# Reading the rows of a sparse expert tile one tile sooner, and ahead of the weights

## The chip, the cores and the metric

The kernel runs on one core of a Trainium2 chip. The metric is the device time of one execution in microseconds (us), lower is better; the figure quoted is the median of several runs. A profile is one further execution, taken by the hardware profiler, with a time of its own.

## What is computed

The reference is a network of four layers on x of shape (8, 512, 128), so 4096 tokens of 128 features. Each layer is an attention-like part and a feed-forward part, each followed by a residual sum and a layer norm. The change touches the feed-forward parts of the third and the fourth layer, which are mixtures of experts with the best two of eight:

```python
logits = xf @ gate_w + gate_b                 # (4096, 8)
top_w, top_i = jax.lax.top_k(logits, 2)
w = softmax(top_w)                            # weights of the two experts
for e in range(8):
    h = act(xf @ w1[e] + b1[e])               # 128 -> 512; relu in the third layer, gelu in the fourth
    out = out + combine[:, e:e+1] * (h @ w2[e] + b2[e])
out = out + gelu(xf @ ws1 + bs1) @ ws2 + bs2  # fourth layer only: a dense, shared expert
```

## The kernel before, in words

The kernel is written by hand: each of five engines has its own program, and semaphores order them. TensorE (PE) multiplies, ScalarE (ACT) and VectorE (DVE) move results out of PSUM, GpSimd (POOL) sends rows to computed addresses by indirect DMA, and SyncE (SP) issues the other DMAs. Nothing is scheduled by a planner; the order of each engine's work is the order in which its program is written. Products of float32 are made from three matmuls on a high and a low half of each operand (`product3`, L481 to L485).

The two sparse stages are one function, `sparse_ffn`. The gate has already written every token's row (128 features, its place of origin, its first expert) into a table in HBM, `slot_x`, sorted by expert. The rows of an expert are cut into tiles of 512; there are at most TILES = 23 tiles, and the program always runs all 23. A job is one tile through its expert (in the fourth layer there are JD = 8 dense jobs first, one for each chunk of 512 tokens, so 31 jobs; in the third JD = 0 and 23 jobs). For a tile t:

- SP reads the tile's rows into one of three buffers (`load_rows`, L2639 to L2645; `xs`, XB = 3) and its expert's weights into one of four (`load_expert`, L2647 to L2655; `ew`, WB = 4). Before it reads rows into a used buffer, it waits for the transposes (`xt_full`) and for the home write (`home_ready`) of tile t - 3. Before it reads weights into a used buffer, it waits until the output of tile t - 4 is staged (`y_staged`). Both addresses are loaded into registers first. These DMAs are all in SP's one program, so what waits there holds up what is written behind it.
- PE turns the rows with four transposes into the bank TX (`turn_in`, L2711), in the job before the tile's own, behind the first of four pieces `up`. DVE makes a high and a low half of TX (`lower_x`, L2883: xt_hi, xt_lo).
- In the job, PE makes four pieces of the hidden layer (`up`, banks H), ACT applies the function to each twice (h, h_hi, L2793 and L2794), DVE makes h_lo (L2957), and PE multiplies back (`down`, three pieces late, banks Y). ACT stages the output (`stage_y`, y_sb, L2783) in the following job, PE turns it (`turn_y`, TY, L2744) and DVE copies it into one of two buffers (`take_y`, ytok, L2910) two jobs after the tile's own, behind the third h_lo.
- The rows of ytok go home: DVE works out for every row the place in `token_y` (`send_home`, L2892 to L2901: home_f, then one of four buffers `home`), and POOL issues four indirect DMAs with them (L2699). `send_home(t)` waits for the rows of tile t, and, from t = 4 on, between its two instructions for the sends of tile t - 4 (L2900), which used the same buffer.

In the kernel before, DVE calls `send_home` for tile j - JD at the end of job j, and SP's order in a stage is: weights 0, 1, 2; rows 0, 1, 2; then weights 3, rows 3, weights 4, rows 4, and so on. After the last job, SP waits for all sends, and the tokens' two outputs are read back, weighted and normed, chunk by chunk.

Of the kernel before, what the change touches and what calls it, by code (L numbers as in the profile page):

```python
# [37 lines left out]
def wait(eng, sem, count):  # L38

    if isinstance(count, int) and count <= 0:  # L40
        return
    eng.wait_ge(sem, count)
# [13 lines left out]
def tile3(ap, n=NB):  # L56
    return ap.rearrange("p (j d) -> p j d", j=n)
# [25 lines left out]
TILES = (2 * NC * CH - E) // CH + E  # L83
# [2464 lines left out]
def sparse_ffn(nc, net, name, gate, first_expert, gelu, shared, last=False):  # L2548
# [5 lines left out]
    JD = shared * NC  # L2554
    JOBS = JD + TILES
    BEHIND = 3
    XB, WB = 3, 4
# [3 lines left out]
    with Layer(nc) as ctx:  # L2561
# [65 lines left out]
        def x_after(j, u):  # L2627

            t = j + 1 - JD
            return t if 0 <= t < TILES and u == (3 if t == 0 else 0) else None  # L2630
# [3 lines left out]
        with nc.Block() as block:  # L2634
            @block.sync
            def _(sp):
                if shared:
                    sp.dma_start(ew[WB - 1][:].bitcast(F32), net.split_w[first_expert + E]).then_inc(dense_loaded, 16)
                def load_rows(t):  # L2639
                    if t >= XB:  # L2640
                        sp.wait_ge(xt_full, t - XB + 1)
                        sp.wait_ge(home_ready, t - XB + 1)
                    row = sp.value_load(row_u[0:1, t:t + 1], min_val=0, max_val=E * SLOTS - CH)
                    sp.dma_start(xs[t % XB][:], net.slot_x[bass.ds(row, CH)].rearrange("(p j) d -> p j d", j=NB)
                                 ).then_inc(xs_loaded[t % XB], 16)  # L2645

                def load_expert(t):  # L2647
                    if t >= WB:
                        sp.wait_ge(y_staged, JD + t - WB + 1)
                    elif shared and t == WB - 1:  # L2650
                        sp.wait_ge(y_staged, JD)
                    e = sp.value_load(e_u[0:1, t:t + 1], min_val=0, max_val=E - 1)
                    sp.dma_start(ew[t % WB][:].bitcast(F32),
                                 net.split_w[bass.ds(e + first_expert, 1)].rearrange("a p n -> p (a n)")
                                 ).then_inc(ew_loaded[t % WB], 16)  # L2655

                sp.wait_ge(table_ready, 1)
                for t in range(WB - 1):
                    load_expert(t)
                sp.wait_ge(gate.sent, 16 * 2 * NB * NC)  # L2660
                for t in range(XB - 1):
                    load_rows(t)
                for t in range(XB - 1, TILES + XB - 1):
                    if t < TILES:
                        load_rows(t)
                    if WB - 1 <= t - XB + WB < TILES:
                        load_expert(t - XB + WB)
                for i in range(2):
                    sp.wait_ge(home_sent[i], 16 * NB * ((TILES + 1 - i) // 2))
                y3 = net.token_y.rearrange("(c j p k) d -> c p j k d", j=NB, p=P, k=2)  # L2670

                def save(c):
                    sp.wait_ge(x_ready, c + 1)
                    if last:
                        sp.dma_start(net.dram["out"][c].rearrange("(j p) d -> p j d", p=P), tile3(x_out[c % 2][:])
                                     ).then_inc(x_saved[c % 2], 16)
                    else:
                        sp.dma_start(net.x_tok[:, c, :], x_out[c % 2][:]).then_inc(x_saved[c % 2], 16)

                for c in range(NC):  # L2680
                    wait(sp, yc_read, c - 1)
                    wait(sp, second_ready, c - 1)
                    sp.dma_start(yc[c % 2][:], y3[c]).then_inc(yc_loaded[c % 2], 16)
                    if c >= 2:
                        save(c - 2)
                for c in range(NC - 2, NC):
                    save(c)
                for i in range(2):
                    sp.wait_ge(x_saved[i], 16 * NC // 2)
# [148 lines left out]
            def _(dve):  # L2838
# [44 lines left out]
                def lower_x(t, which):  # L2883
                    if which == 0:
                        dve.wait_ge(xt_full, t + 1)
                        dve.tensor_copy(xt_hi[t % 2][:], TX[:]).then_inc(xt_hi_ready, 1)
                    else:
                        dve.wait_ge(xt_hi_ready, t + 1)
                        dve.tensor_tensor(xt_lo[t % 2][:], TX[:], xt_hi[t % 2][:].bitcast(F32),
                                          ALU.subtract).then_inc(xt_lo_ready, 1)  # L2890

                def send_home(t):  # L2892
                    dve.wait_ge(xs_loaded[t % XB], 16 * (t // XB + 1))
                    wait(dve, home_ready, t)
                    dve.scalar_tensor_tensor(out=home_f[:], in0=xs[t % XB][:, :, D + 1], scalar=e_t[:, t:t + 1],
                                             in1=xs[t % XB][:, :, D], op0=ALU.not_equal, op1=ALU.add
                                             ).then_inc(home_stepped, 1)
                    dve.wait_ge(home_stepped, t + 1)
                    if t >= 4:
                        dve.wait_ge(home_sent[t % 2], 16 * NB * (t // 2 - 1))  # L2900
                    dve.tensor_tensor(home[t % 4][:], home_f[:], inv[:, t, :], ALU.max).then_inc(home_ready, 1)  # L2901

                def take_y(j):
                    t = j - JD
                    dve.wait_ge(y_turned, j + 1)
                    if t < 0:
                        dve.tensor_tensor(net.x_tok[:, j, :], TY[:], net.x_tok[:, j, :], ALU.add).then_inc(y_taken, 1)
                    else:
                        wait(dve, home_sent[t % 2], 16 * NB * (t // 2))
                        dve.tensor_copy(ytok[t % 2][:], TY[:]).then_inc(y_taken, 1)  # L2910

                def gates():
                    dve.wait_ge(g_exp, 1)
                    link(dve.tensor_scalar(s1[:], e2[:], 1.0, None, ALU.add))
                    link(dve.reciprocal(w1[:], s1[:]))
                    dve.tensor_tensor(w2[:], e2[:], w1[:], ALU.mult).then_inc(w_ready, 1)
# [34 lines left out]
                if not shared:  # L2951
                    lower_x(0, 0)
                    lower_x(0, 1)
                for j in range(JOBS):
                    for u in range(KT):
                        dve.wait_ge(h_hi_ready, j * KT + u + 1)
                        dve.tensor_tensor(h_lo[u][:], h[u][:], h_hi[u][:].bitcast(F32),  # L2957
                                          ALU.subtract).then_inc(h_lo_ready, 1)
                        if u == 2 and j >= 2:
                            take_y(j - 2)  # L2960
                        for which in range(2):
                            if u >= which and x_after(j, u - which) not in (None, 0):
                                lower_x(x_after(j, u - which), which)
                        if x_after(j, u) == 0:
                            lower_x(0, 0)
                            lower_x(0, 1)
                    if j >= JD:
                        send_home(j - JD)
                    if j == AT_GATES:
                        gates()  # L2970
                take_y(JOBS - 2)
# [183 lines left out]
```

## Time and profile before

| what | value |
|---|---|
| median of 3 runs | 2411.11 us |
| lowest, highest run | 2410.69, 2418.7 us |
| profiled execution, its own time | 2420.25 us |
| its span, first to last instruction | 2418.4 us |
| PE busy | 1941.1 us (80% of the span) |
| DVE busy | 1596.1 us (66%) |
| ACT busy | 1261.8 us (52%) |
| POOL busy | 678.9 us (28%) |
| mean granted TensorE clock | 0.906 |

How to read it: shares of busy time are means over stages with different limits. The third layer's sparse stage lies at about 1606 to 1800 us of the span, the fourth's at about 2138 to 2372 us, so what the change is worth is read from the waits in these two stretches. A PE that is busy is not PE at its peak, as matmuls are pipelined and the profile models their ends: one of 512 columns is shown with some 0.39 us, while the next may start 0.23 us after it.

### The profile page before, as it was taken

Reading aid. Unit: us, or ns where it says so; the run is one execution under the profiler, and the core shown is the slowest. Engines: PE = TensorE matmul, PEld = TensorE weight load, DVE = VectorE, ACT = ScalarE, POOL = GpSimd, SP = SyncE. Lnnn points to the kernel's source line nnn. Section 1 sums busy time; section 2 is a strip of 40 time slices with the busy share of each in tenths; the row PEclk is TensorE's granted clock in tenths of the full one; section 3 lists DMA queues with packets and bytes.
Section 4 is the critical chain, followed back from the end, with each engine's and each line's share of the span. In section 5 each row is a group of like instructions: output and inputs, shape, how many; then the busy total and the mean of one; then the engine's idle time right before and its main releaser. Section 6 shows DMA issues by size and latency. Waiting matters only on the chain. (4 is left out here: it accounts for less than half of the span.)

```text
span 2418.4 us, 38529 instructions
## 1 busy us (share of the span) xinstructions
PE 1941.1 (80%) x11700; PEld 1421.7 (59%) x11700; DVE 1596.1 (66%) x4248; ACT 1261.8 (52%) x2205; POOL 678.9 (28%) x703
## 2 busy tenths in 40 slices
PE   4999999768555999969999999929954877669990
PEld 3777777545433777746666666527742766547770
DVE  4777777479866555557777777636655766546764
ACT  3666656446333544446666666517755222158773
POOL 2000000149513544410011111125651033322663
PEclk9999999889766999979999999959976999879995
DMA  4011101033103445520011101025632000033553
GB/s 135 23 25 26 30 22 26 18 124 156 41 25 89 139 149 183 175 62 19 23 32 31 30 27 31 23 105 197 211 113 82 5 26 26 27 106 118 202 183 109
DMA packets 94094, 191.91 MB, mean 79 GB/s; under 512 B 15372, under 2 KB 54223, under 8 KB 86816
## 3 DMA queue, kind: packets, MB, share of 16 engines
q1 hardware_dynamic: 75712, 142.38, 18.3%
q0 software_dynamic: 18272, 48.21, 6.2%
q8 instruction: 52, 0.85, 0.1%
q14 instruction: 58, 0.48, 0.1%
HBM read 105.04 MB, written 57.72 MB: 67 GB/s over the span
## 5 line engine op out<-in xcount | busy, mean ns | idle before, releaser
L1043 ACT ACTIVATE L_attn_probs<-L_attn_SE 128x384 f32<-128x384 f32 (+1 forms) x640 | 335.2, 534 | 325.7 <-PE L_attn_SE L847 177.2
L1149 DVE TENSOR_REDUCE L_attn_mx<-L_attn_SM 128x1 f32<-128x256 f32 (+3 forms) x1024 | 398.8, 435 | 123.5 <-PE L_attn_SM L814 60.4
L348 POOL TENSOR_TENSOR rstd<-ve,m_half 128x4 f32<-128x4 f32 x48 | 51.9, 1081 | 1085.2 <-DVE ve L342 1085.0
L823 PE MATMUL L_attn_SE<-L_attn_qm_st,L_attn_k_head 128*128 128x256 f32 (+2 forms) x1024 | 322.2, 382 | 4.2 <-DVE L_attn_qm_st L1169 2.0
L814 PE MATMUL L_attn_SM<-L_attn_k_head,L_attn_q_st 128*128 128x256 f32 (+2 forms) x1024 | 311.8, 379 | 9.8 <-DVE L_attn_mx L1149 9.2
L2699 POOL DMA_INDIRECT token_y<-L_ffn_ytok,L_ffn_home x184 | 196.6, 1068 | 212.6 <-DVE L_ffn_ytok L2910 164.2
L2957 DVE TENSOR_TENSOR L_ffn_h_lo<-L_ffn_h,L_ffn_h_hi 128x512 fp32r<-128x512 f32 x216 | 150.4, 696 | 123.9 <-ACT L_ffn_h_hi L2794 119.6
L814 PEld LDWEIGHTS L_attn_SM<-L_attn_k_head,L_attn_q_st 128*128 128x128 f32 x1024 | 192.2, 195 | 56.0 <-DVE L_attn_mx L1149 29.5
L823 PEld LDWEIGHTS L_attn_SE<-L_attn_qm_st,L_attn_k_head 128*128 128x128 f32 x1024 | 189.1, 195 | 36.2 <-ACT L_attn_probs L1043 20.8
L2793 ACT ACTIVATE L_ffn_h<-L_ffn_H,L_ffn_ew 128x512 f32<-128x512 f32 x216 | 149.7, 693 | 107.2 <-PE L_ffn_H L485 100.3
L889 PE MATMUL L_attn_OT<-L_attn_probs,L_attn_vals 128*32 128x256 f32 (+3 forms) x2048 | 150.5, 400 | 1.3 <-ACT L_attn_probs L1043 1.2
L2794 ACT ACTIVATE L_ffn_h_hi<-L_ffn_H,L_ffn_ew 128x512 fp32r<-128x512 f32 x216 | 148.9, 689 | 0.0
L275 POOL DMA_INDIRECT slot_x<-L_ffn_g_xrow,L_ffn_g_slot x128 | 125.4, 980 | 47.3 <-issue 30.5
L1616 DVE TENSOR_TENSOR ter_h_lo<-ter_hid,ter_h_hi 128x512 fp32r<-128x512 f32 x96 | 76.5, 799 | 90.6 <-ACT ter_h_hi L1561 90.1
L2268 POOL TENSOR_TENSOR L_ffn_acc<-L_ffn_acc,L_ffn_yw 128x512 f32<-128x512 f32 x64 | 104.2, 1659 | 40.7 <-DVE L_ffn_yw L2504 40.7
L831 PE MATMUL L_attn_SM<-L_attn_masks,ident 128*128 128x512 bf16 x256 | 100.5, 393 | 17.4 <-DMA L_attn_k_head<-L_attn_k_st 7.8
L483 PE MATMUL ter_B<-ter_h_hi,ter_w_hi 128*128 128x512 f32 x256 | 104.8, 409 | 2.4 <-DVE ter_h_lo L1616 1.9
L485 PE MATMUL ter_B<-ter_h_hi,ter_w_lo 128*128 128x512 f32 x256 | 102.0, 398 | 0.0
L484 PE MATMUL ter_B<-ter_h_lo,ter_w_hi 128*128 128x512 f32 x256 | 101.9, 398 | 0.0
L842 PE MATMUL L_attn_SE<-L_attn_masks,ident 128*128 128x512 bf16 x256 | 100.0, 391 | 0.9 <-DVE L_attn_qm_st L1169 0.9
L836 PE MATMUL L_attn_SM<-L_attn_masks,ident 128*128 128x128 bf16 x512 | 96.0, 229 | 0.0
L847 PE MATMUL L_attn_SE<-L_attn_masks,ident 128*128 128x128 bf16 x512 | 95.5, 227 | 0.0
(430 smaller groups left out, 4750.6 us busy)
## 6 DMA issues: line engine op xcount, KB each, us to landing
L_ffn_ew<-split_w SPq DMA_DIRECT2D x47, 1026.5 KB, 5.4
split_w<-es_both POOLq DMA_DIRECT2D x34, 512.0 KB, 4.8
slot_x<-es_zero SPq DMA_DIRECT2D x8, 2080.0 KB, 10.6
L_attn_k_head<-L_attn_k_st SPq DMA_DIRECT2D x256, 64.0 KB, 2.0
L_ffn_wt<-L_ffn_weight_rows SPq DMA_DIRECT2D x8, 2048.0 KB, 7.1
x_tok<-x_new SPq DMA_DIRECT2D x48, 256.0 KB, 2.3
L_ffn_xs<-slot_x SPq DMA_DIRECT2D x46, 260.0 KB, 4.7
es_raw<-in_L_ffn_w POOLq DMA_DIRECT2D x34, 256.0 KB, 4.6
```

The source lines that it names most:

```text
L275: pool.indirect_dma_start(self.net.slot_x, bass.IndirectOffsetOnAxis(self.slot[:, c, i:i + 1], 0), self.xrow[:, i % NB, :], None).then_inc ...
L483: pe.matmul(out, w_hi, x_hi, start=start, stop=False)
L814: mm = pe.matmul(SM[s % 2][:, col:col + nb * P], q_st[g % 2][:, a * P:(a + 1) * P], k_head[g][:, r, b0 * P:(b0 + nb) * P], start=not windo ...
L823: mm = pe.matmul(SE[s % NSE][:, col:col + nb * P], k_head[g][:, r, a * P:(a + 1) * P], qm_st[g % 2][:, b0 * P:(b0 + nb) * P], start=not wi ...
L889: mm = pe.matmul(OT[QUAD * r:QUAD * r + QUAD, u0 * P:(u0 + nu) * P], vals[:, a, GH * g + r, :], probs[(g * N + b * GH + r) % NP][:, used:u ...
L1043: act.activation(probs[(g * N + s) % NP][:, lo:hi], SE[s % NSE][:, lo:hi], ACT.Exp).then_inc(exp_done, 1)
L1149: last = dve.tensor_reduce(mx[:, GH * g + r, a:a + 1], SM[s % 2][:, used:used + nu * P], AX.X, ALU.max)
L2268: pool.tensor_tensor(acc[:, at(c)], acc[:, at(c)], yw[k % 2][:], ALU.add).then_inc(acc_ready, 1)
L2699: pool.indirect_dma_start(net.token_y, bass.IndirectOffsetOnAxis(home[t % 4][:, j:j + 1], 0), ytok[t % 2][:, blk(j)], None, bounds_check=2 ...
L2793: act.activation(h[u][:], H[u][:], func, bias=bias)
L2794: act.activation(h_hi[u][:], H[u][:], func, bias=bias).then_inc(h_hi_ready, 1)
L2957: dve.tensor_tensor(h_lo[u][:], h[u][:], h_hi[u][:].bitcast(F32), ALU.subtract).then_inc(h_lo_ready, 1)
```

## The change

SP reads the rows of the first three tiles (all three buffers) before the loop, and then in each step the rows of a tile and after them the weights of the same tile. DVE calls `send_home` one job sooner: for tile 0 before the first job in the third layer, and for tile j + 1 - JD at the end of job j. Two lines fewer stand in SP's program, so the lines behind it have numbers lower by two.

```diff
@@ sparse_ffn, SP
                 sp.wait_ge(gate.sent, 16 * 2 * NB * NC)
-                for t in range(XB - 1):
+                for t in range(XB):
                     load_rows(t)
-                for t in range(XB - 1, TILES + XB - 1):
-                    if t < TILES:
-                        load_rows(t)
-                    if WB - 1 <= t - XB + WB < TILES:
-                        load_expert(t - XB + WB)
+                for t in range(XB, TILES):
+                    load_rows(t)
+                    load_expert(t)
@@ sparse_ffn, DVE
                 if not shared:
                     lower_x(0, 0)
                     lower_x(0, 1)
+                    send_home(0)
                 for j in range(JOBS):
...
-                    if j >= JD:
-                        send_home(j - JD)
+                    if 0 <= j + 1 - JD < TILES:
+                        send_home(j + 1 - JD)
```

SP in the third layer, from the read of rows 2 on, before. `xs` are the rows and `ew` the weights; TENSOR_LOAD and ISA load and use the registers of an address. The wait stands at the first row of a read.

```order
L2644 DMA L_ffn_xs<-slot_x 128x520
L2652 TENSOR_LOAD L_ffn_e_u
L2652 ISA x2
L2653 ISA
L2653 DMA L_ffn_ew<-split_w 128x2053
L2643 TENSOR_LOAD L_ffn_row_u
L2643 ISA x2
L2644 ISA
L2644 DMA L_ffn_xs<-slot_x 128x520
```

The same place in the changed kernel:

```order
L2644 DMA L_ffn_xs<-slot_x 128x520
L2643 TENSOR_LOAD L_ffn_row_u
L2643 ISA x2
L2644 ISA
L2644 DMA L_ffn_xs<-slot_x 128x520
L2652 TENSOR_LOAD L_ffn_e_u
L2652 ISA x2
L2653 ISA
L2653 DMA L_ffn_ew<-split_w 128x2053
```

Behind rows 2 came weights 3 and then rows 3; now rows 3 come first and weights 3 behind them, and so on with one tile each.

DVE in the third layer, from the halves of tile 0 through the first job, before. `home_f` and `home` are the two instructions of `send_home`, here for tile 0.

```order
L2886 CAST L_ffn_xt_hi<-L_ffn_TX 128x512
L2889 TENSOR_TENSOR L_ffn_xt_lo<-L_ffn_TX,L_ffn_xt_hi 128x512
L2957 TENSOR_TENSOR L_ffn_h_lo<-L_ffn_h,L_ffn_h_hi 128x512
L2886 CAST L_ffn_xt_hi<-L_ffn_TX 128x512
L2957 TENSOR_TENSOR L_ffn_h_lo<-L_ffn_h,L_ffn_h_hi 128x512
L2889 TENSOR_TENSOR L_ffn_xt_lo<-L_ffn_TX,L_ffn_xt_hi 128x512
L2957 TENSOR_TENSOR L_ffn_h_lo<-L_ffn_h,L_ffn_h_hi 128x512 x2
L2895 SCALAR_TENSOR_TENSOR L_ffn_home_f<-L_ffn_xs,L_ffn_e_t 128x4
L2901 TENSOR_TENSOR L_ffn_home<-L_ffn_home_f,L_ffn_inv 128x4
```

The same place in the changed kernel:

```order
L2884 CAST L_ffn_xt_hi<-L_ffn_TX 128x512
L2887 TENSOR_TENSOR L_ffn_xt_lo<-L_ffn_TX,L_ffn_xt_hi 128x512
L2893 SCALAR_TENSOR_TENSOR L_ffn_home_f<-L_ffn_xs,L_ffn_e_t 128x4
L2899 TENSOR_TENSOR L_ffn_home<-L_ffn_home_f,L_ffn_inv 128x4
L2956 TENSOR_TENSOR L_ffn_h_lo<-L_ffn_h,L_ffn_h_hi 128x512
L2884 CAST L_ffn_xt_hi<-L_ffn_TX 128x512
L2956 TENSOR_TENSOR L_ffn_h_lo<-L_ffn_h,L_ffn_h_hi 128x512
L2887 TENSOR_TENSOR L_ffn_xt_lo<-L_ffn_TX,L_ffn_xt_hi 128x512
L2956 TENSOR_TENSOR L_ffn_h_lo<-L_ffn_h,L_ffn_h_hi 128x512 x2
L2893 SCALAR_TENSOR_TENSOR L_ffn_home_f<-L_ffn_xs,L_ffn_e_t 128x4
L2899 TENSOR_TENSOR L_ffn_home<-L_ffn_home_f,L_ffn_inv 128x4
```

The pair for tile 0 stands ahead of the first job, and the pair at that job's end is now the one for tile 1; every later pair is likewise one job sooner.

## Rows read from the trace of the kernel before

**Rows 1.** Chain that ended last, fourth layer: start us, us, what.

```profile
2200.86 0.59 ACT L_ffn_y_sb L2783
...
2203.35 4.69 DMA L_ffn_xs<-slot_x
2208.09 0.65 PE L_ffn_TX L2715 x4
```

**Rows 2.** PE's waits, 1625 to 1800 us (third layer): total us, times, longest.

```profile
PE L_ffn_TX L2715 <- DMA L_ffn_xs<-slot_x: 9.4, 12, 1.5
PE L_ffn_TY L2744 <- DVE L_ffn_ytok L2910: 0.9, 1, 0.9
PE L_ffn_H L483 <- DVE L_ffn_xt_lo L2889: 0.6, 1, 0.6
```

**Rows 3.** PE's waits, 2190 to 2345 us (fourth layer).

```profile
PE L_ffn_TX L2715 <- DMA L_ffn_xs<-slot_x: 8.0, 10, 1.7
PE L_ffn_H L483 <- DVE L_ffn_xt_lo L2889: 3.1, 2, 2.3
PE L_ffn_Y L483 <- DVE L_ffn_h_lo L2957: 0.5, 1, 0.5
```

**Rows 4.** Timeline of SP, third layer, weight reads: start us, us of issuing, what.

```profile
1636.98 0.34 SPq L2653 DMA_DIRECT2D L_ffn_ew<-split_w  x1
...
1765.17 0.34 SPq L2653 DMA_DIRECT2D L_ffn_ew<-split_w  x1
```

**Rows 5.** Timeline of SP, fourth layer, weight reads and one row read.

```profile
2202.18 0.33 SPq L2653 DMA_DIRECT2D L_ffn_ew<-split_w  x1
2203.35 0.33 SPq L2644 DMA_DIRECT2D L_ffn_xs<-slot_x  x1
2208.66 0.33 SPq L2653 DMA_DIRECT2D L_ffn_ew<-split_w  x1
...
2216.00 0.33 SPq L2653 DMA_DIRECT2D L_ffn_ew<-split_w  x1
...
2336.88 0.33 SPq L2653 DMA_DIRECT2D L_ffn_ew<-split_w  x1
```

**Rows 6.** Chain that ended last, dense jobs of the fourth layer, 2150 to 2190 us.

```profile
2162.88 0.44 PE L_ffn_TY L2744 x4
...
2168.88 0.44 PE L_ffn_TY L2744 x4
```

**Rows 7.** Windows: busy us of PE, PEld, DVE, ACT, POOL; PEclk, DMA share, GB/s.

```profile
1636.00:1766.00 130.00, 121.14 (x589) 95.65 (x587) 89.68 (x169) 101.44 (x167) 75.75 (x70) 1.00 0.62 211
2202.00:2337.00 135.00, 126.17 (x611) 99.72 (x610) 93.42 (x174) 108.22 (x177) 73.09 (x69) 1.00 0.60 210
```

**Rows 8.** Timeline of DVE, one copy of an output and what follows it.

```profile
2271.63 0.68 DVE L2910 COPY L_ffn_ytok<-L_ffn_TY 128x512 f32<-128x512 f32 x1
...
2273.23 0.16 DVE L2901 TENSOR_TENSOR L_ffn_home<-L_ffn_home_f,L_ffn_inv 128x4 uint32<-128x4 f32 x1
2274.10 0.69 DVE L2957 TENSOR_TENSOR L_ffn_h_lo<-L_ffn_h,L_ffn_h_hi 128x512 fp32r<-128x512 f32 x1 [0.71 <-ACT L_ffn_h_hi L2794]
2274.71 0.68 DVE L2886 CAST L_ffn_xt_hi<-L_ffn_TX 128x512 fp32r<-128x512 f32 x1
```

**Rows 9.** Timeline of POOL, that tile's first and fourth send; tile 20's fourth.

```profile
2273.14 0.98 POOL L2699 DMA_INDIRECT token_y<-L_ffn_ytok,L_ffn_home  x1 [1.17 <-DVE L_ffn_ytok L2910]
...
2277.24 0.98 POOL L2699 DMA_INDIRECT token_y<-L_ffn_ytok,L_ffn_home  x1 [0.30 <-issue]
...
2359.81 0.99 POOL L2699 DMA_INDIRECT token_y<-L_ffn_ytok,L_ffn_home  x1 [0.30 <-issue]
```

**Rows 10.** Timeline of DVE, the last copy, behind the last job.

```profile
2362.15 0.69 DVE L2910 COPY L_ffn_ytok<-L_ffn_TY 128x512 f32<-128x512 f32 x1 [4.06 <-DMA token_y<-L_ffn_ytok,L_ffn_home]
```

**Rows 11.** Tile xs: its 46 reads, issue to landing.

```profile
DMA to landing us min/median/max: 2.5/4.7/6.3
```

**Rows 12.** DMA view, 2271 to 2282 us: busy tenths in 40 slices of 0.275 us.

```profile
DMA  8979996300000945379997999699965000020000
```

## The prediction

> **What bounds the kernel now.** I read the chain that ended last first, then PE's waits in the two sparse expert stages, then the times at which SP issues, then DVE and POOL. A *job* is one tile of 512 rows through an expert; E_t is the read of tile t's weights (1 MB), R_t the read of its rows (260 KB), both issued by SP. Jobs are counted from the first sparse one.
>
> In the chain, every second job of the sparse stages looks like [rows 1]: ACT writes a y_sb at 2200.86, that frees a weight buffer, SP issues E (2202.18 [rows 5]), and only behind it R (2203.35), which takes 4.69 to land and lets PE start its transposes at 2208.09. PE has been idle before them. The reader should see that R waits for nothing of its own: it stands behind E in SP's queue, and E waits for y_staged. The code says the same: R_t comes after E_t, E_t waits for the y of tile t-4, which is staged at the start of job t-2, and R_t is wanted just after the start of job t-1. That leaves about one job, less the 2.5 us from y_sb to R's issue, for 4.7 us of transfer.
>
> The sum of it is in PE's waits: 9.4 us in 12 waits in the third layer [rows 2], 8.0 us in 10 waits in the fourth [rows 3]; the weights do not occur in either list.
>
> The spacing of E's issues shows it from another side. In the third layer the 18 jobs from 1636.98 to 1765.17 take 128.19, or 7.12 each [rows 4]; in the fourth the 19 from 2202.18 to 2336.88 take 134.70, or 7.09 each. They alternate: 2202.18 to 2208.66 is 6.48, 2208.66 to 2216.00 is 7.34 [rows 5]. The short ones are PE's own pace: the dense jobs of the fourth layer, which have no TX transposes, follow each other every 6.00 (2162.88 to 2168.88), and four transposes take 0.44 [rows 6], together 6.44; I use 6.45. The granted clock is 1.00 (2.4 GHz) in both stretches already [rows 7], so nothing is to be gained or lost there by closing gaps.
>
> **The change, part by part.** No instruction is added: 46 R, 46 E and 46 pairs of home operations remain.
>
> *R a tile sooner.* SP's order becomes R_t, E_t, R_t+1, E_t+1. R_t now stands behind E_t-1, which waits for the y staged at the start of job t-3, so it goes out one whole job earlier than now, about 1.2 after that E (2202.18 to 2203.35 [rows 5]). R also needs its buffer: three buffers, freed by the transposes and the home operation of tile t-3. The latter moves from the end of DVE's job t-3 to the end of job t-4, just about when the E ahead is issued. Both parts of the change are needed for this. R then has one job (6.45) more than the 4.7 it takes, and even the slowest landing, 6.3 [rows 11], is some 4 us early. E's issue does not move: its wait is the same, and R_t ahead of it left a job before. At a stage's start E_3 goes behind R_3, but is wanted three jobs (19 us) later; nothing.
>
> *What that is worth.* From below: the listed waits, 9.4 + 8.0 = 17.4. From above: all that exceeds 6.45, (128.19 - 18 x 6.45) + (134.70 - 19 x 6.45) = 12.1 + 12.2 = 24.2. Of this the other waits stay: 0.6 + 0.9 in the third layer, 3.1 + 0.5 in the fourth [rows 2, 3]. 24.2 - 5.1 = **19.1**, which I take; the listed waits are lower because the profile lets a matmul end later than its pitch. PE is late next, at 6.45 per job, with DVE at 93 of 135 us and ACT at 108 [rows 7].
>
> *The wait that comes nearer.* send_home(t) writes home[t % 4], and must wait until the four sends of tile t-4 have landed (L2900). These start after DVE's copy into ytok in job t-2. Today the write follows at the end of job t, more than two jobs later; now at the end of job t-1. Counted from the start of the copy at 2271.63: the home write of the same job is at 2273.23, 1.60 after it [rows 8], so it is now wanted at 1.60 + 6.45 = 8.05. POOL issues the first send at 2273.14 and the fourth at 2277.24 [rows 9], 5.61 after the copy. The trace does not print the landing of a send; I bound it. From below, a send with nothing beside it: the fourth of tile 20 is issued at 2359.81 [rows 9], and the copy that waits for it starts at 2362.15 [rows 10], 2.34. From above, the slowest row read behind a weight load, 6.3 [rows 11]. So the sends are down L = 7.95 to 11.9 after the copy. The nearest row is the DMA engines' busy share from 2271 to 2282: it falls to nothing after slice 31 of 40, at 2279.5 [rows 12], 7.9 after the copy (the 2 further on is past the landing), with E and R of that job in between. I take L = 8.0: no wait. A little later costs nothing either, since DVE's next h_lo starts only at 2274.10, 0.87 after the home write [rows 8]; and what a single late send costs, DVE takes back: from the home write to the next copy are six steps of about 0.61 (2274.10 to 2274.71 [rows 8]) or less, say 3.2. The loop copy, landing, home write, copy two jobs later then takes L + 3.2, against 2 x 6.45 = 12.9. It binds only if L stays above 9.7. For single late ones I set 1 us.
>
> POOL: 1.17 idle before a tile's sends after a short job [rows 9], so it keeps up at 6.45. The tail after the last job (12 sends in a row) is not touched.
>
> **Sum**: -19.1 + 1 = -18. The profiled execution took 2420.25, 9.1 over the median of 2411.11; it would become 2402, the median 2393.
>
> **Rivals.**
>
> *Half given back.* L sits above 9.7, say at 10.3 (5.61 plus the median row read, 4.7 [rows 11]). Then a job takes (10.3 + 3.2) / 2 = 6.75, and 37 x 0.30 = 11 of the 24 stay; with the other waits in part hidden behind it the gain is 8 to 13: **2401**. For it: home write and landing meet within 0.1 us by my own numbers, and E, R and sends of a job share the DMA engines. Against it: the engines quiet at 2279.5 [rows 12].
>
> *Slower: the home wait becomes a wall.* The same place, but L is held back by the bulk loads up to the slowest read, 11.9. The loop takes 15.1, 7.55 a job against 7.10 now: 37 x 0.45 = +17, **2428**. It decides from L = 2 x 7.10 - 3.2 = 11.0. For it: in the old order every second job was long and left room that now goes. Against it: 3 us more than [rows 12] show, in every job. The Trainium skill has a rule for this mechanism ("DMA: Bandwidth & Descriptors", section "Queues, rings and completion order"): a transfer's semaphore increment is a strongly ordered write, which lands only after every earlier write of that DMA engine, across its queues. By that rule the sends would be counted only when the E and R issued before them are down. Here the engines are quiet by 2279.5, so the trace gives the rule nothing to hold back in that job; whether it does in others no row shows.
>
> *No change.* The rows come sooner, and something else is waited for in the same place, the weights first of all (they then follow the rows), or R is still late because its buffer is not free: the change would not do what it says. **2411**. Against it: no weight wait in [rows 2, 3], and E's time does not move.
>
> **How the numbers follow.** Forecast 0.70; half given back 0.13; no change 0.11; slower 0.06. A measurement of this kernel can tell about 0.5% (12 us) from nothing: the bounds are 2399 and 2423. The forecast lies below 2399 nearly always (own range 2387, if all 24.2 goes, to 2399), half given back does so in one case of three: faster 0.71, same 0.22, slower 0.07. The range, 2387 to 2406, holds the forecast and most of the half case and leaves out most of no change and the slower one.
>
> **What would show it.** Right: PE's list of waits has no xs in the sparse stages after the first tile; E's issues come every 6.45 in both (third layer 18 jobs in about 117.5); R lands a job before its transposes. Half or slower: DVE waits for token_y in front of the home write, and jobs go beyond 6.45 with them. Wrong altogether: TX still waits for xs, or H for ew, or the granted clock falls below 1.00 in these stretches.

## The result, and the profile after

The changed kernel took 2387.57, 2387.67 and 2389.53 us, a median of 2387.67, and the kernel before 2414.9 beside it. A fourth run of the changed kernel, at 4748.46, twice as long for a reason that nothing here shows, is left out of the ratio; with it the median is 2388.6. The ratio is 0.9884, with a 95% interval of 0.9841 to 0.9926: faster, by 27 us between the medians and 28 by the ratio, where 18 were forecast. The profiled execution took 2387.57, its span is 2385.8, its mean granted clock 0.903.

What answers to [rows 2, 3] are PE's waits in the fourth layer after the change, from 2160 to 2335 us (engine, tile and line, what it waited for: us in total, times, longest):

```profile
PE L_ffn_H L483 <- DVE L_ffn_xt_lo L2887: 3.9, 4, 2.3
PE L_ffn_TY L2742 <- DVE L_ffn_ytok L2908: 0.9, 1, 0.9
PE L_ffn_Y L483 <- DVE L_ffn_h_lo L2956: 0.5, 1, 0.5
```

TX no longer waits for xs. In the third layer, from 1625 to 1750 us, PE's list is empty. The chain tells the same as against [rows 1]: PE goes from its matmuls straight into the transposes, with no DMA between them.

```profile
2196.40 0.24 PE L_ffn_H L485
2196.64 0.44 PE L_ffn_TX L2713 x4
2197.08 0.23 PE L_ffn_Y L483
```

SP's timeline, third layer and then fourth (start us, us of issuing, what), answers to [rows 4, 5]:

```profile
1629.05 0.34 SPq L2653 DMA_DIRECT2D L_ffn_ew<-split_w  x1
1630.21 0.34 SPq L2644 DMA_DIRECT2D L_ffn_xs<-slot_x  x1
1635.50 0.34 SPq L2653 DMA_DIRECT2D L_ffn_ew<-split_w  x1
...
1745.39 0.34 SPq L2653 DMA_DIRECT2D L_ffn_ew<-split_w  x1
...
2178.48 0.33 SPq L2653 DMA_DIRECT2D L_ffn_ew<-split_w  x1
...
2283.87 0.34 SPq L2653 DMA_DIRECT2D L_ffn_ew<-split_w  x1
2287.39 0.34 SPq L2644 DMA_DIRECT2D L_ffn_xs<-slot_x  x1
2290.34 0.33 SPq L2653 DMA_DIRECT2D L_ffn_ew<-split_w  x1
...
2304.71 0.33 SPq L2653 DMA_DIRECT2D L_ffn_ew<-split_w  x1
```

The 18 jobs of the third layer now take 116.34 us, or 6.46 each (128.19 before); the alternation of long and short jobs is gone. The 19 of the fourth take 126.23 (134.70 before). The windows, in the columns of [rows 7], still show a granted clock of 1.00, and PE busy through the third layer's whole window:

```profile
1629.00:1746.00 117.00, 117.00 (x581) 95.83 (x580) 87.34 (x164) 100.36 (x164) 74.86 (x69) 1.00 0.68 234
2178.00:2305.00 127.00, 124.89 (x613) 100.90 (x612) 91.62 (x175) 109.08 (x177) 74.55 (x69) 1.00 0.65 224
```

The wait that came nearer is there too: DVE waits for the sends in front of nearly every home write. First its waits in the two stages, from 1625 and from 2160 us:

```profile
DVE L_ffn_home L2899 <- DMA token_y<-L_ffn_ytok,L_ffn_home: 16.9, 17, 2.2
...
DVE L_ffn_home L2899 <- DMA token_y<-L_ffn_ytok,L_ffn_home: 20.8, 17, 2.9
```

Then its timeline, two copies with the home writes behind them (answers to [rows 8]; the brackets hold the idle time just before and what ended it):

```profile
1691.64 0.68 DVE L2908 COPY L_ffn_ytok<-L_ffn_TY 128x512 f32<-128x512 f32 x1
...
1693.83 0.16 DVE L2899 TENSOR_TENSOR L_ffn_home<-L_ffn_home_f,L_ffn_inv 128x4 uint32<-128x4 f32 x1 [0.62 <-DMA token_y<-L_ffn_ytok,L_ffn_home]
...
1698.11 0.68 DVE L2908 COPY L_ffn_ytok<-L_ffn_TY 128x512 f32<-128x512 f32 x1
...
1700.31 0.17 DVE L2899 TENSOR_TENSOR L_ffn_home<-L_ffn_home_f,L_ffn_inv 128x4 uint32<-128x4 f32 x1 [0.65 <-DMA token_y<-L_ffn_ytok,L_ffn_home]
```

The write at 1700.31 waits for the sends whose copy began at 1691.64, a job before the copy at 1698.11. So L, from the copy to the home write that it lets go, is 8.67 here; 8.0 was taken. The two waits shown are about 0.6 us, the mean of the list is 1.0 in the third layer and 1.2 in the fourth, and the third layer's jobs are 6.46 all the same. In the fourth the last two are not: from 2290.34 to 2304.71 (SP's timeline above) they take 7.19 each, 1.4 us more together than two of 6.46. There the chain that ended last runs through a late send and the home write to xt_lo, which PE waits for:

```profile
2287.23 6.01 DMA token_y<-L_ffn_ytok,L_ffn_home
...
2293.33 0.16 DVE L_ffn_home L2899
...
2295.21 0.70 DVE L_ffn_xt_lo L2887
```

**By stretch.** I cut both profiles where the stages' first reads are issued (each length is a difference of two such times, in us):

| stretch | before | after | difference |
|---|---|---|---|
| start to the first weight read of the third layer's sparse stage | 1606.2 | 1597.7 | -8.5 |
| third layer's stage, to its first read-back | 194.5 | 182.4 | -12.1 |
| from there to the first dense weight read of the fourth | 337.0 | 333.5 | -3.5 |
| fourth layer's stage, to its first read-back | 234.5 | 225.6 | -8.9 |
| the rest | 46.2 | 46.5 | +0.3 |

The two stages gave 21.0 of the 32.6 us between the spans. The other 12 come from stretches that the change doesn't touch, so the first question is what they are; the second, which part of the change did the work; the third, what the home wait costs.

### The profile page after: what moved, and what is told of

Read it like the earlier page. It is cut to its first block and busy times, and to the rows that moved or that the text cites. A ratio compares the mean times of both kernels' runs of the same rounds, so it can differ in the third digit from the quotient of the medians.

```text
span 2385.8 us, 38529 instructions
## 1 busy us (share of the span) xinstructions
PE 1930.8 (81%) x11700; PEld 1419.6 (60%) x11700; DVE 1582.6 (66%) x4248; ACT 1263.2 (53%) x2205; POOL 679.7 (28%) x703
## 5 line engine op out<-in xcount | busy, mean ns | idle before, releaser
L823 PEld LDWEIGHTS L_attn_SE<-L_attn_qm_st,L_attn_k_head 128*128 128x128 f32 x1024 | 189.2, 195 | 36.4 <-ACT L_attn_probs L1043 20.8
## 6 DMA issues: line engine op xcount, KB each, us to landing
slot_x<-es_zero SPq DMA_DIRECT2D x8, 2080.0 KB, 10.5
```

What stands on the lines that cost most here:

```text
L823: mm = pe.matmul(SE[s % NSE][:, col:col + nb * P], k_head[g][:, r, a * P:(a + 1) * P], qm_st[g % 2][:, b0 * P:(b0 + nb) * P], start=not wi ...
```

## Experiments

### The change again, each half alone, and more home buffers

Four kernels ran on one chip, beside 17 runs of the kernel before: median 2419.22, from 2405.94 to 2427.26.

**The changed kernel once more.**

> The changed kernel once more, in five rounds beside the kernel before. Theory A (the two sparse stages alone): they gain 12.1 and 8.9 us between the two profiles, 21 us; over many runs of both kernels the difference of the medians is 20 to 24 us and what exceeds it comes from executions of the kernel before that lost time at their start, before any line of the change. Rival B (the change also speeds the rest): every run of the changed kernel starts fast and every run of the kernel before slow, and the difference stays at 28 us or more.

Median 2393.31 (2385.57 to 2400.09), ratio 0.9902, interval 0.9874 to 0.9930. Its profiled execution took 2398.81, yet its two stages take 182.6 and 224.0, as short as above. What is longer is the start, where the third layer's first weights are read at 1607.1, and the stretch between the stages (336.9 for 333.5). So the changed kernel too has executions with the later start; the 8.5 us above are none of its gain.

**SP's new order alone,** with the home write in its old place:

```diff
@@ the changed kernel, DVE
-                    send_home(0)
                 for j in range(JOBS):
...
-                    if 0 <= j + 1 - JD < TILES:
-                        send_home(j + 1 - JD)
+                    if j >= JD:
+                        send_home(j - JD)
```

> SP's new order, DVE's home write left at the end of the tile's own job. What the prediction says (both parts are needed): R then waits for a home write that comes at the end of job t-3, hardly before the weights used to go, so most of the waits at TX stay and the gain is under 6 us. Rival (it is enough that the rows are not behind the 1 MB): R is issued about 1 us sooner and lands in about 2.5 to 3 us instead of 4.7, some 2 us before it is wanted; no TX waits, jobs of 6.45, a gain of 20 to 24 us, the same as the whole change or 1 to 2 us better since no home write waits for sends.

Median 2398.84 (2387.48 to 2402.80), ratio 0.9918, interval 0.9889 to 0.9948; stages of 182.5 and 223.8. SP's order alone removes all waits of TX for xs behind a stage's start. Its SP timeline shows how:

```profile
1691.27 0.34 SPq L2644 DMA_DIRECT2D L_ffn_xs<-slot_x  x1
1692.42 0.34 SPq L2653 DMA_DIRECT2D L_ffn_ew<-split_w  x1
```

Rows now go out ahead of the weights, but no job sooner: the wait for the old home write holds them until 1691.27, and their transposes run at 1695.80, 4.5 us later. In the kernel before the rows of a tile are issued a median of 5.0 us before their transposes, in the changed kernel 10.2, here 4.5 in almost every job. It is enough, since rows that are issued ahead of the read of 1 MB land sooner than rows 1.2 us behind it. The tile xs between 1650 and 1740 us, the kernel before and then this one:

```profile
DMA to landing us min/median/max: 4.4/5.0/6.3
```

```profile
DMA to landing us min/median/max: 2.6/2.8/4.2
```

The weights, now behind the rows, land later instead, a median of 6.7 us after their issue for 5.4 in the same stretch, and no list has a wait for them.

**DVE's sooner home write alone,** in SP's old order (the kernel before with the lines of the second hunk of the change).

> DVE's home write a job sooner, SP's old order. Rows still stand behind the weights of their own tile, so both theories expect the old waits at TX (8 to 10 us in each stage) and the old time within 3 us; a few DVE waits for sends appear, behind short jobs, without cost. If the time falls by 10 us or more, the buffer and not the queue was what the rows waited for.

Median 2423.57 (2407.22 to 2427.68), ratio 1.0011, interval 0.9987 to 1.0035. PE's waits in the third and the fourth layer:

```profile
PE L_ffn_TX L2715 <- DMA L_ffn_xs<-slot_x: 8.1, 14, 1.0
...
PE L_ffn_TX L2715 <- DMA L_ffn_xs<-slot_x: 12.0, 11, 2.2
```

No gain, and the wait is as it was: rows behind the weights go out no sooner, whatever frees their buffer.

**Eight home buffers** in the changed kernel, so that a home write waits for sends of eight tiles back (the buffer that the sends read changes with it):

```diff
-        home = [sb(f"home{i}", [P, NB], U32) for i in range(4)]
+        home = [sb(f"home{i}", [P, NB], U32) for i in range(8)]
...
-                    if t >= 4:
-                        dve.wait_ge(home_sent[t % 2], 16 * NB * (t // 2 - 1))
+                    if t >= 8:
+                        dve.wait_ge(home_sent[t % 2], 16 * NB * (t // 2 - 3))
```

> The changed kernel with eight home buffers instead of four, so that the home write waits for the sends of tile t-8 and never finds them open. Theory A: the 17 waits of 16.9 and 20.8 us on DVE in the two stages vanish; they cost next to nothing in the third layer (jobs are at 6.46 already) and 1 to 2 us in the fourth, where the last two jobs took 7.0 and 7.4; so 0 to 3 us faster than the changed kernel. Rival (the home wait is the next wall): 5 us or more faster.

Median 2388.77 (2384.90 to 2399.09), ratio 0.9900, interval 0.9871 to 0.9928. DVE no longer waits in front of the home write, and the stages take 182.2 and 224.0: what they take with the wait in the repeated changed kernel (182.6, 224.0). The last two jobs of the fourth stage take 6.46 each here and in the repeat, where the first profile has 7.19. So the wait cost 1.4 us in that execution and nothing in the repeat; the medians cannot tell it from nothing.

### The start of the program

The late start is visible in the first 30 us. In the timeline of the kernel before, DVE's q_bias, a step on 128x4 numbers, stands beside POOL's clearing of k_head (engine, line, operation, out<-in):

```profile
20.07 7.05 POOL L750 MEMSET L_attn_k_head<- 128x2048 f32 x4
20.38 6.76 DVE L1273 TENSOR_SCALAR L_attn_q_bias<-L_attn_raw 128x4 f32<-128x4 f32 x1
27.18 0.20 ACT L1108 ACTIVATE spare<-L_attn_raw 128x1 f32<-128x1 f32 x1 [8.24 <-DVE L_attn_q_bias L1273]
```

The same lines in the profile after the change:

```profile
19.80 7.08 POOL L750 MEMSET L_attn_k_head<- 128x2048 f32 x4
20.12 1.54 DVE L1273 TENSOR_SCALAR L_attn_q_bias<-L_attn_raw 128x4 f32<-128x4 f32 x1
21.69 0.20 ACT L1108 ACTIVATE spare<-L_attn_raw 128x1 f32<-128x1 f32 x1 [3.01 <-DVE L_attn_q_bias L1273]
```

The step takes 6.76 in the one and 1.54 in the other, and ACT, which waits for it, goes on at 27.18 or 21.69. In every profile of the kernels without the wait below, 6.76 goes with a third layer that begins at 1606 to 1608, and 1.53 or 1.54 with 1597 to 1598. What follows makes the delay longer. The delayed chain ends in four copies of 64 KB into k_head, issued by SP, which PE waits for. In the kernel before they are issued from 29.48 on, behind the first of the reads of weights that POOL issues next (27.06); after the change from 24.16 on, ahead of them (26.83). The landing of the four copies and PE's wait for them, the kernel before and then after the change:

```profile
DMA to landing us min/median/max: 7.7/9.3/9.4
41.25 0.59 PE L831 MATMUL L_attn_SM<-L_attn_masks,ident 128*128 128x512 bf16 x1 [7.83 <-DMA L_attn_k_head<-L_attn_k_st]
```

```profile
DMA to landing us min/median/max: 2.0/2.0/2.0
28.28 0.58 PE L831 MATMUL L_attn_SM<-L_attn_masks,ident 128*128 128x512 bf16 x1 [0.18 <-DMA L_attn_k_head<-L_attn_k_st]
```

So 5.3 us at the issue are 13.0 at PE, of which 8.5 are left at the third layer. All five profiles with 6.76 show this wait of 7.8 to 8.2 us, all others 0.2.

The Trainium skill ("SBUF — State Buffer", section "Who interferes with whom") has VectorE and GpSimd share a pair of SBUF ports as an exclusive lock for some kinds of step, one engine waiting until the other's instruction ends. The rows agree that the step waits beside the MEMSETs. Taken as a wait for one of the four, the rule gives 1.76 at most, an estimate from the row above (7.05 / 4): that covers the 1.54 and not the 6.76, and there the measurement decides.

The test lets POOL wait for q_bias in the first layer before it clears k_head, in both kernels:

```diff
+                if name == WEIGHTS[0][0]:
+                    pool.wait_ge(bias_ready, 1)
                 for g in range(GROUPS):
                     pool.memset(k_head[g][:].bitcast(F32), 0.0).then_inc(zeroed, 1)
```

**The kernel before with it.**

> The kernel before, with one wait more at the program's start: in the first layer POOL clears k_head only after DVE has made q_bias, so that the two no longer run beside each other. Theory (the start decides the spread): the q_bias step (L1273) takes 1.5 us in every execution, the third layer's first weights are read at about 1598 us, the runs lie close together near the fast end of the kernel before, median 2407 to 2412, 8 to 12 us under the median of the unpinned kernel in this call (2419), ratio about 0.996. Rival (the spread comes from elsewhere, the granted clock between the layers for one): q_bias may be short, but the runs still spread over 2406 to 2427 and the median stays near 2419. Second rival: the wait itself costs as much as it saves (POOL's clearing ends some 2 us later and the first scores wait for it): runs close together, but at the slow end.

Median 2412.09 (2408.94 to 2421.42, 12 runs), 6 under the 2418.06 of the kernel before in that call; ratio 0.9988, interval 0.9969 to 1.0006. So the level is near the forecast one, but the interval does not exclude that the wait is worth nothing in this kernel. **The changed kernel with it:**

> The changed kernel with the same wait at the start. Theory: median 2384 to 2389, little spread, 20 to 24 us under pin_before (ratio to pin_before 0.990 to 0.992), and the two sparse stages as in the changed kernel, 182.5 and 224 us. Rival (part of the 21 to 26 us between the unpinned kernels is the change's doing outside the two stages): the pinned pair differs by more than 24 us. If pinning does nothing, both kinds of run appear again, near 2387 and near 2399.

Median 2388.45, and the six runs lie between 2386.84 and 2391.25, 4.4 us apart, where they were 14.5 apart without it (a second set of six, below, is 11.2 apart). q_bias in the kernel before and in the changed kernel, both with the wait:

```profile
20.02 0.23 DVE L1275 TENSOR_SCALAR L_attn_q_bias<-L_attn_raw 128x4 f32<-128x4 f32 x1
```

```profile
20.52 0.23 DVE L1275 TENSOR_SCALAR L_attn_q_bias<-L_attn_raw 128x4 f32<-128x4 f32 x1
```

The step alone takes 0.23; even the 1.54 was mostly waiting. The third layer begins at 1594.4 and 1595.6. The pair differs by 23.6, within the 20 to 24 expected.

A third call put three such kernels side by side: **SP's order alone with the wait,**

> SP's new order alone, with the home write where it was, and the wait at the program's start that keeps the runs close together. Theory (SP's order is the whole gain, DVE's sooner home write is worth nothing): median within 2.5 us of the pinned changed kernel, 2386 to 2391, jobs of 6.46 in the third layer. Rival (the sooner home write is worth some 5 us, which the unpinned medians of 2398.84 and 2393.31 left open): median 2392 to 2396.

**the changed kernel with it,**

> The pinned changed kernel once more, on the same chip as the two others of this call: median 2386 to 2391.

**and the kernel before with it.**

> The pinned kernel before once more, for a second profile and the difference to the pinned changed kernel. Theory (the whole gain lies in the two sparse stages): median 2410 to 2413, 20 to 24 us over pin_after2, and the two stages in this profile longer than the pinned changed kernel's 182.9 and 225.1 us by as much as the medians differ, within 3 us. Rival: the difference is over 24, or the stages account for less than 18 of it, so that some of the gain comes from a part the change doesn't touch.

Medians 2388.45 (2386.70 to 2389.68), 2388.22 (2383.78 to 2394.99) and 2414.10 (2410.41 to 2420.53). First, the sooner home write is worth nothing that these runs can tell: 0.2 us between the first two, so the 5 us between their medians without the wait were not DVE's part. Second, the medians of the pair differ by 25.9, more than the 24 that I had set as the bound for a gain outside the stages. The profiles show none there: the two profiled executions differ by 22.2 (2410.41 and 2388.21), their stages by 26.4 (193.3 and 239.2 before against 182.6 and 223.5), and the other stretches go the other way. (In the first pinned pair the profiled executions differ by 19.5, their stages by 20.9.) The bound was too low, for a reason that PE's waits of the kernel before with the wait at the start, fourth layer, show:

```profile
PE L_ffn_TX L2717 <- DMA L_ffn_xs<-slot_x: 10.5, 9, 2.2
```

They are 8.5 in the pinned kernel's other profile, 8.0 in [rows 3] and 12.0 in the kernel with DVE's half of the change. The old order's fourth stage took 234.5, 235.6, 238.5 and 239.2 in four profiles; in the six other profiles with SP's new order, whole weights and at least four home buffers it took 223.5 to 225.1. What the change removes is itself not the same in every execution. The two long ones have one job of 10.5 us each, where no other job of the four stages is over 8.9. In it PE waits 2.2 us for rows, and then its matmuls start 0.43 us apart, not 0.23. In the kernel before with the wait at the start, second profile (the last line is a window, columns as in [rows 7]):

```profile
2245.68 0.85 PE L2717 MATMUL L_ffn_TX<-ident,L_ffn_xs 128*128 128x128 f32 x4 [2.24 <-DMA L_ffn_xs<-slot_x]
...
2246.75 0.63 PE L484 MATMUL L_ffn_Y<-L_ffn_h_lo,L_ffn_ew 128*128 128x512 f32 x1
2247.17 0.63 PE L485 MATMUL L_ffn_Y<-L_ffn_h_hi,L_ffn_ew 128*128 128x512 f32 x1
...
2244.00:2250.00 6.00, 4.33 (x16) 3.60 (x17) 1.75 (x5) 1.96 (x4) 3.93 (x4) 0.72 0.67 229
```

The granted clock of these 6 us is 0.72, a mean of its two levels (1.2 and 2.4 GHz), with 1.00 in the 6 us ahead of them and in the 6 behind; in the other profile with such a job it is 0.81 in the 6 us around that wait. What PE does from 2246.17 to 2249.82, 3.65 us, takes 2.15 a job later (2254.12 to 2256.27), so the clock cost 1.5 us there. Against the pinned kernel's other profile the stage is 3.6 longer: 2.0 are in the list of waits for rows, 1.5 are this clock. The stages of the new order with four home buffers or more have no such wait and no such stretch. Why that one row read came so late is open; it wasn't tried.

### What holds the sends, and the wall

**Half the weights.**

> The changed kernel, but from tile 4 on only the first half of an expert's weights is read (the low halves and the biases stay those of an earlier tile), so that E moves some 0.5 MB where it moved 1 MB. DVE's waits for token_y in front of the home write show when the sends land. If the bulk loads hold the sends back (shared DMA engines, or increments that wait for earlier writes): these waits fall from 12 to 17 us a stage to under 6. If the sends need that long by themselves (POOL's four issues and a landing of about 2.3): they stay at 12 to 17. The time is that of the changed kernel within 5 us either way, since PE sets 6.45 a job and waits for neither: jobs of 6.46 in the third layer.

This kernel leaves half of the weights of most tiles unread, so its output is not the network's; it serves to time the sends alone.

```diff
-                    sp.dma_start(ew[t % WB][:].bitcast(F32),
-                                 net.split_w[bass.ds(e + first_expert, 1)].rearrange("a p n -> p (a n)")
+                    n = ECOLS if t < WB else EW
+                    sp.dma_start(ew[t % WB][:, 0:n].bitcast(F32),
+                                 net.split_w[bass.ds(e + first_expert, 1), :, 0:n].rearrange("a p n -> p (a n)")
```

DVE's waits in front of the home write, third and fourth layer:

```profile
DVE L_ffn_home L2900 <- DMA token_y<-L_ffn_ytok,L_ffn_home: 0.9, 3, 0.5
...
DVE L_ffn_home L2900 <- DMA token_y<-L_ffn_ytok,L_ffn_home: 1.4, 5, 0.4
```

From 16.9 and 20.8 to 0.9 and 1.4: the weight reads do hold the sends back. The stages take 182.3 and 223.8 all the same; the one run, 2397.68, has the late start (q_bias 6.76). The waits that go are 16.0 and 19.4 us, about 1 us for each of the 17 in a stage, not the 3.9 of the slower rival (11.9 for 8.0). The rule named beside that rival (the Trainium skill, "DMA: Bandwidth & Descriptors", section "Queues, rings and completion order") agrees in direction; whether increments are held in order or the engines are merely shared, this run cannot tell.

**Three home buffers,** so that the home write must wait for sends whose copy is in the same job (here too the sends' buffer changes with it):

```diff
-        home = [sb(f"home{i}", [P, NB], U32) for i in range(4)]
+        home = [sb(f"home{i}", [P, NB], U32) for i in range(3)]
...
-                    if t >= 4:
-                        dve.wait_ge(home_sent[t % 2], 16 * NB * (t // 2 - 1))
+                    if t >= 3:
+                        dve.wait_ge(home_sent[(t - 3) % 2], 16 * NB * ((t - 3) // 2 + 1))
```

> The changed kernel with three home buffers where it has four: the home write of tile t must then wait for the sends of tile t-3, whose rows are copied in the same job, so the wait that is nearly free with four buffers becomes the wall of the rival that ended slower. The prediction's loop (copy, sends land L later, home write, 3.2 to the next copy) is then run once a job: a job takes L + 3.2. With L = 8.0 as taken that is 11.2, with L = 8.8 it is 12.0, with L = 11.9 (held back by the bulk loads) 15.1. Some 38 jobs of 6.45 become that long: 2390 + 38 x 4.75 = 2570 with L = 8.0, 2390 + 38 x 5.55 = 2601 with 8.8, 2719 with 11.9; more if the granted clock falls below 1.00 in the gaps. If the loop is wrong (the home write doesn't hold up the next copy, because DVE's order leaves slack), the time stays under 2500.

2563.68 us (one run). DVE's timeline, one turn of the loop:

```profile
1699.46 0.69 DVE L2908 COPY L_ffn_ytok<-L_ffn_TY 128x512 f32<-128x512 f32 x1
...
1707.18 0.16 DVE L2899 TENSOR_TENSOR L_ffn_home<-L_ffn_home_f,L_ffn_inv 128x4 uint32<-128x4 f32 x1 [6.30 <-DMA token_y<-L_ffn_ytok,L_ffn_home]
...
1710.26 0.69 DVE L2908 COPY L_ffn_ytok<-L_ffn_TY 128x512 f32<-128x512 f32 x1
```

From copy to home write 7.72, from there to the next copy 3.08, together 10.80. The loop is the one that the prediction drew (L + 3.2), and L is 7.7 in this slow program. Over the whole stage a job took 10.47 (18 jobs in 188.50). PE's granted clock fell with the gaps, in the window over that stage (columns as in [rows 7]):

```profile
1650.00:1835.00 185.00, 139.56 (x548) 103.07 (x547) 77.15 (x156) 96.72 (x156) 67.34 (x69) 0.87 0.42 134
```

So the wall exists, one buffer away: three buffers cost 175 us, four at most the 1.4 seen above, eight nothing.

## Why the prediction was right, and where it was wrong

**What bounds, and the step on R: right.** Rows behind the weights in SP's queue were the wait, and moving them ahead removed it: SP's order alone gives the whole gain.

**"Both parts of the change are needed for this": wrong.** With SP's order alone the time is the same (2388.45 against 2388.22). The prediction counted only when R is issued, and there it was right: 10.2 us ahead in the changed kernel, about 5 before. It left out that R's 4.69 to land was a price of standing behind 1 MB: ahead of it the median is 2.8. With that number 4.5 us are enough, and the home write may stay.

**The sum: right for its profile, low for the kernel.** By the spacing of E, the two stages gained 11.85 + 8.47 = 20.3 against the 19.1 taken, and 21.0 from end to end. "The other waits stay" holds in the fourth layer (over 6.45 a job, 3.7 us remain; 3.6 forecast) and not in the third (0.2 remain; 1.5 forecast). The 1 us for late sends was paid in this execution: 1.4 of those 3.7 are the last two jobs. But the profile before had the shortest fourth stage of the old order that any run showed. Its two stages took 429.0 together, the other three profiles of the old order 428.9 to 432.5, and the seven of SP's new order with whole weights and at least four home buffers 406.1 to 408.0: 23.8 between the means. With the start pinned, 24 runs of the kernel before have a median of 2413.0 and 12 of the changed one 2388.3, a gain of about 25 us. So the step that failed is the removed wait, 19.1 less 1 for the sends, where the stages gave 20.9 to 26.4 and the pinned medians 25: it was taken from one execution as if each were alike. Part of what was missing is the clock. That "nothing is to be gained or lost there by closing gaps" held for the profile that it was read from, and not for two of the other three, where a wait for rows cost some 1.5 us of clock besides. The upper bound of 24.2 was one execution's too.

**"It would become 2402, the median 2393": the step of the level failed.** The profiled execution after took 2387.57, 14.4 less than 2402: 3.0 in the stages (21.0 for 18), the rest where nothing was changed. The gain by the ratio, set on the 2411.11 that the forecast started from, gives 2383, below even the range's lower end of 2387. The prediction noted that the profile stood 9.1 over the median and did not look for the stretch: the profile had the late start (q_bias 6.76), while 2411.11 was a median of low runs (17 further ones: 2419.22). A forecast is of a difference; here its two ends were executions of different starts, and the ratio, by their times with both starts among the runs of before and none of the late ones in the three after, shows 28 where the pinned pair shows 25.

**L: 8.67 in the rows above against 8.0 taken,** still under the 9.7 at which the loop binds. So "half given back" and the wall did not come: 2 x 6.47 = 12.94 is 8.67 from the copy to the home write, and 4.27 from there to the next copy, where three buffers show that 3.08 would do. There is 1.2 us of room in a turn of two jobs. A wait on a DVE with room is hardly a cost: 31.1 us of it stand in the list of the pinned changed kernel and 37.7 in that of the profile above, and between the medians of the pinned kernels with and without it lie 0.2 us.

**No change: fell,** as no weight wait took the place of xs, and **the clock stayed at 1.00** in both stages after the change, as forecast; it was the old order that could lose it.

## What to carry to other kernels

A transfer's latency read from a trace belongs to its place in the queue: a 260 KB read needs 5.0 us behind a 1 MB one and 2.8 ahead of it, and 64 KB copies need 2.0 us or 9.3 by what moves beside them. So reordering two reads may save more than issuing one sooner. A wait that is long in a list costs only what its loop cannot absorb; work out the loop's length, and change the buffer count both ways to see where the wall stands. When a profile lies well off the median, find out in which stretch before forecasting from it.

## What the runs showed of the hardware that was not expected

- A DVE step on 128x4 numbers took 0.23 us alone and 1.54 or 6.76 beside four MEMSETs of POOL (7.05 together). With all that follows, the later case begins the third layer some 9 us later than the earlier.
- Four copies of 64 KB that SP issues landed after 2.0 us ahead of POOL's reads of weights and after a median of 9.3 beside them.
- Between executions of much the same program the granted clock differs in stretches where PE has gaps. Between the two sparse stages, the same piece of the linear part (251 and 252 matmuls) took 57.9 us at 0.89 before and 53.0 at 1.00 after (windows, columns as in [rows 7]):

```profile
1945.70:2003.60 57.90, 44.28 (x251) 37.65 (x250) 37.62 (x110) 15.21 (x26) 17.50 (x22) 0.89 0.08 26
```

```profile
1925.50:1978.50 53.00, 38.48 (x252) 32.39 (x251) 36.21 (x103) 15.06 (x26) 17.48 (x22) 1.00 0.08 29
```

These 4.9 us cover the 3.5 in the table by stretch, and no experiment explains them: in all other profiles this stretch between the stages took 336 to 340 us, whichever kernel ran. What sets the clock there was not tried.
